# The last pair of experts inside the loop instead of in a copy of its code

**Profiler page.** The page is one execution under the profiler, slowest core; times in us unless marked ns, Lnnn a source line. Parts: engine busy times, 40 slices in busy tenths (PEclk is TensorE's granted clock), DMA queues, the critical chain, the costliest instruction groups (busy, mean ns, idle before and its releaser), DMA issues.

```text
span 644.0 us, 12062 instructions
## 1 busy us (share of the span) xinstructions
PE 552.7 (86%) x3567; PEld 491.3 (76%) x3568; DVE 329.6 (51%) x812; ACT 323.0 (50%) x646; POOL 229.5 (36%) x258
## 2 busy tenths in 40 slices
PE   4897868799999989897776439999999999999991
PEld 2466558799999889865666328898989889889881
DVE  2574826266556635264864673455453544453530
ACT  3493435166466636337675223456454555544530
POOL 3300174154554503347000013354454445354441
PEclk9896679699999979989796558999999999999997
DMA  8923052234444323352024005344452445253221
GB/s 277 373 82 130 10 171 58 94 94 167 161 132 151 105 92 136 109 171 91 33 67 163 1 18 157 98 106 106 106 159 45 120 106 151 39 163 48 34 40 21
DMA packets 51091, 70.59 MB, mean 110 GB/s; under 512 B 6832, under 2 KB 42928, under 8 KB 51056
## 3 DMA queue, kind: packets, MB, share of 16 engines
q1 hardware_dynamic: 40352, 50.04, 23.7%
q0 software_dynamic: 10704, 20.10, 14.4%
HBM read 49.80 MB, written 20.33 MB: 109 GB/s over the span
## 4 chain that ended last, share of the span: by engine, by line
PE 68%; DVE 12%; issue 7%; ACT 5%; DMA 3%; POOL 1%; SPq 1%; DVEq 1%; POOLq 0%; ACTq 0%
PE PA L1413 23%; PE PD L1413 19%; PE PC L1413 8%; PE PC L1282 4%; PE PC L1575 3%; PE PD L1282 3%; PE PB L1276 2%; PE PA L1282 2%; DVE ys L990 1%; DVE wlo L1096 1%; ACT xn L587 1%; PE PB L1425 1%; DVE stats L860 1%; DMA xg<-xn_rows,row_x 1%; PE PB L1557 1%
## 5 line engine op out<-in xcount | busy, mean ns | idle before, releaser
L1413 PE MATMUL PD<-whi,hhi 128*128 128x256 f32 x420 | 123.3, 294 | 0.0
L1413 PE MATMUL PD<-wlo,hhi 128*128 128x256 f32 x420 | 119.3, 284 | 0.0
L1413 PE MATMUL PD<-whi,hlo 128*128 128x256 f32 x420 | 119.3, 284 | 0.0
L541 POOL DMA_INDIRECT out<-ys,row_o x35 | 55.8, 1595 | 105.3 <-DVE ys L1233 105.0
L1413 PEld LDWEIGHTS PD<-wlo,hhi 128*128 128x128 f32 x420 | 80.9, 193 | 0.0
L1413 PEld LDWEIGHTS PD<-whi,hlo 128*128 128x128 f32 x420 | 80.8, 192 | 0.0
L1413 PEld LDWEIGHTS PD<-whi,hhi 128*128 128x128 f32 x420 | 80.7, 192 | 0.1
L818 ACT ACTIVATE hhi<-PC 128x512 fp32r<-128x512 f32 x70 | 38.0, 595 | 67.7 <-PE PC L1575 67.7
L521 POOL DMA_INDIRECT xg<-xn_rows,row_x x38 | 39.3, 1035 | 89.9 <-DVEq L974 72.3
L466 POOL DMA_INDIRECT xg<-xn_rows,row_x x40 | 41.0, 1024 | 80.0 <-DVEq L974 46.6
L473 POOL DMA_INDIRECT y_rows<-ys,row_y x40 | 42.1, 1054 | 75.9 <-ACT ys L677 70.2
(11 more groups left out here) (233 smaller groups left out, 1307.2 us busy)
## 6 DMA issues: line engine op xcount, KB each, us to landing
raw<-w SPq DMA_DIRECT2D x16, 1024.0 KB
raw<-L_ffn_W_in SPq DMA_DIRECT2D x8, 1024.0 KB
raw<-L_ffn_W_out SPq DMA_DIRECT2D x8, 512.0 KB
y_rows<-ys SPq DMA_DIRECT2D x8, 512.0 KB, 8.3
xn_rows<-xn SPq DMA_DIRECT2D x8, 512.0 KB, 3.5
xs<-x SPq DMA_DIRECT2D x4, 512.0 KB, 6.5
cx<-ctx SPq DMA_DIRECT2D x4, 512.0 KB, 6.9
ys<-y_rows SPq DMA_DIRECT2D x4, 512.0 KB, 4.4
```

The costliest lines, as they stand in the source:

```text
L541: pool.indirect_dma_start(out, bass.IndirectOffsetOnAxis(ap=row_o[:, j:j + 1], axis=0), ys[:, j % 2, :], None, compute_op=ALU.add).then_in ...
L1413: mm = pe.matmul(dst, a[k], b[k], start=(first and k == 0 and a is lhs_hi and b is rhs_hi), stop=(last and k == n - 1 and a is lhs_lo))
```

**Timings so far.**

| | before |
|---|---|
| median of 3 runs | 644.23 us (641.95 to 648.24) |
| profiled execution | 645.89 us, its span 644.0 us |
| TensorE matmul busy | 552.7 us (86%) |
| VectorE busy | 329.6 us (51%) |
| ScalarE busy | 323.0 us (50%) |
| GpSimd busy | 229.5 us (36%) |
| mean granted TensorE clock | 0.909 |
| share of "issue" in the chain that ended last | 7% |

**Computes.**

```python
# L0 experts: 2048 tokens, H=256, E=8 experts, K=2, F=512, capacity C=640
logits = xf @ Wg; probs = softmax(logits); top_vals, top_idx = top_k(probs, 2)
loc = place of the token in its expert;  keep = loc < C
buf[e, loc] = xf of the kept tokens;     inp = buf[:, :C]
hid = einsum('ech,ehf->ecf', inp, W_in); a, g = split(hid, 2)
hid = gelu(a) * g
out_e = einsum('ecf,efh->ech', hid, W_out)
y = sum over the 2 choices of out_e[e, loc] * gate
x = x + tanh(g_ffn[0]) * y
# then L1: masked causal attention with q, k, v from x and ctx, then 8 experts with silu
```

**Patch.** TensorE's loop now runs four turns, and `expert0` always turns the rows of the next expert. After expert 7 that is a ninth one, which no product uses. Its rows are gathered by GpSimd with the row numbers of expert 0 (`e % E`), and VectorE gives the count that TensorE waits for ahead of the third group. The loops of ScalarE and VectorE stay as they are.

```diff
@@ GpSimd, gather0
-                        ap=row_x[:, e * CT + t:e * CT + t + 1], axis=0)).then_inc(g0_in[s], 16)
+                        ap=row_x[:, e % E * CT + t:e % E * CT + t + 1], axis=0)).then_inc(g0_in[s], 16)
@@ GpSimd, main
             for e in range(E):
-                if e + 2 < E:
+                if e + 2 <= E:
                     pool.wait_ge(xt0_done, (e + 1) * PAIRS)
                     gather0(e + 2, behind=e)
                 scatter0(e)
@@ VectorE
             hid0(E - 1)
+            dve.sem_inc(xt0_lo, PAIRS)
@@ TensorE
-            def expert0(i, par, e, more=True):
+            def expert0(i, par, e):
                 def run(width):
                     hid0(e, width)
                     out0(par, e, width, [0])
-                    if more:
-                        xt0(i + par, 1 - par, e + 1, 0)
-                        xt0(i + par, 1 - par, e + 1, 1)
+                    xt0(i + par, 1 - par, e + 1, 0)
+                    xt0(i + par, 1 - par, e + 1, 1)
                     out0(par, e, width, [1, 2])
-                    if more:
-                        xt0(i + par, 1 - par, e + 1, 2)
+                    xt0(i + par, 1 - par, e + 1, 2)
                     out0(par, e, width, range(3, CT))
...
-            with pe.Fori(0, E // 2 - 1) as i:
+            with pe.Fori(0, E // 2) as i:
                 for par in range(2):
                     expert0(i, par, i * 2 + par)
-            for par in range(2):
-                expert0(E // 2 - 1, par, E - 2 + par, more=par == 0)
```

**Predicted.** The prediction took TensorE to set the pace, busy almost without a gap through the experts. Its sum was 644.2 - 5.8 (gap and slow matmuls) + 1.1 (transposes) + 3 (way out) = 642.5 us, between 638.5 and 646.5.

**Effect.** New time over old: 0.9887, so faster.

The changed kernel takes 637.48 us (median of 6 runs, 636.02 to 639.53) against 644.58 us for the kernel before (median of 6, 641.95 to 648.24). The ratio is 0.9887, with a 95% interval of 0.9857 to 0.9917: 7 us faster. The prediction was 642.5 us, with a range from 638.5 to 646.5 us. The experiments further down are compared with 643.89 us, the median of 13 runs of the kernel before.

The account below looks back on a forecast made before the run.

Parts of the forecast that it names:

- Gap ahead of expert 6: TensorE entering the last pair: 3.90 us gap should cost like the loop's way back, 0.49 us; 3.4 us saved.
- Slow matmuls behind that gap: First two steps of expert 6, 2.90 and 2.36 us against 1.44 later, at a lower clock: 2.4 us saved.
- Turned rows of the ninth expert: In expert 7, eight and two added transposes, 0.87 and 0.22 us on the chain: 1.1 us added.
- five extra gathers: Issued during expert 6, when GpSimd is mostly idle; nothing counted, about 3 us of waiting in the slower case.
- The way out of the loop: End of expert 7, into code behind the loop: 2.6 us of gap and perhaps 1 us lower clock; 3 us likeliest.

**Why the prediction was wrong.**

The prediction said 642.5 us, and the kernel took 637.48. It had the gain at expert 6 right and the sign of the change at the end of expert 7 wrong. The main cause of the gain is that TensorE no longer jumps over code that it has never run, neither into expert 6 nor out of expert 7. Where the last pair was put back into a copy, and all the rest of the change was kept, the kernel took 647.45 us, 0.4% more than the kernel before.

- **Gap ahead of expert 6: right.** Expected to go from 3.90 to about 0.5 us, since it reaches code that has run already. It went to 0.44 us, so 3.5 us were saved.
- **Slow matmuls behind that gap: right.** Expected were 2.4 us. The first two steps went from 5.26 to 3.13 us, so 2.1 us were saved, with the granted clock at 1.00 (2.4 GHz) instead of 0.51 (nearly all of it at 1.2 GHz).
- **Turned rows of the ninth expert: right.** Expected were 1.1 us. The ten transposes took 0.87 and 0.22 us on the chain. Nothing waited for the five extra gathers: GpSimd had issued the last by 232.2 us, and the transposes came at 256.42 us.
- **The way out of the loop: wrong, and this is the step that failed.** The prediction took the 3.90 us at expert 6 for the price of leaving a loop into new code. It therefore let 3 us come back at the end of expert 7. In fact the 1.33 us of gap that stood there went to nothing, and the first context product went from 5.41 to 3.72 us because the clock no longer fell. That is 3.0 us saved where 3 were to be paid, an error of 6 us.

The trace of the kernel before already spoke against that price. Ahead of expert 1, in the middle of the loop's first turn, there is a gap of the same kind with slow steps behind it, and TensorE does not leave a loop there:

```profile
117.36 4.39 issue
121.74 2.92 PE PA L1413 x12
124.67 2.56 PE PC L1413 x12
```

With the last term corrected the sum from the rows is 3.5 + 2.1 - 1.1 + 3.0 = 7.5 us, and the ratio of 0.9887 is 7.3 us of 644.58. The median of after lies 7.1 us below that of before. The interval of the ratio leaves room for 5.4 to 9.2 us, so the agreement does not show each term.

What makes the gap was shown with two other forms of the copied pair. With only the branches that the data take, TensorE ran from the loop straight into new code without a gap, and the kernel took 636.66 us. With the two branches swapped, the gap ahead of expert 6 fell from 3.90 to 0.21 us, and one of 2.59 us came up ahead of expert 7, now the one reached by a jump. That kernel ran once, with 636.92 us. So it is neither the end of a loop nor new code as such, but a jump over a branch of a hundred and more matmuls that has not run. Among the experts of the kernel before, that happened three times: ahead of expert 1 (4.39 us), ahead of expert 6 (3.90 us) and behind expert 7 (1.33 us). In the changed kernel the first is left, with 4.46 us. The jump behind expert 7 is made there too, but over the branch that experts 1 and 5 have run, and it is free. Expert 2 fits too: TensorE jumped over a branch that expert 0 had run, into one that had not run, and stood for 0.49 us. What sets the size of a gap stays open. A jump over two such branches cost 4.39 us in one place and 2.59 in another, and the one ahead of expert 6 cost 3.90 us in the kernel before and 4.97 with the pair put back.

That the gap is the wait for instructions is my reading: the profile calls it only "issue". The instruction queue supports it. The kernel before:

```profile
q8 instruction: 19, 0.31, 0.2%
```

and the kernel after:

```profile
q8 instruction: 14, 0.23, 0.2%
```

(packets, MB, share). The kernel after has one more turn and no copy, and 5 packets fewer. So the copy was about 5 packets, and the fourth turn added none: instructions of the loop are not fetched anew in each turn. The kernel whose copy had no unused branches moved 17 packets. The Trainium skill says in "Runtime: NRT & Kernel Launch", under "Instruction fetch mechanics", that fetching ahead is sequential and that a taken branch to a target outside what is held forces a fetch that execution waits for. The trace agrees for the jumps over new branches, with 3.90 us at expert 6. The same section gives TensorE an instruction memory of 128 KiB beside its sentence on a window of two pages. The trace goes with the larger: the loop's body, about as long as the copy with its 0.08 MB, was run again from the top with gaps of at most 0.49 us.

Two things in the profiled executions are not explained by these steps. In the kernel before, TensorE stood idle in four experts of width 256 for 0.29 to 0.35 us ahead of the seventh step, for example in expert 4:

```profile
194.72 0.39 PE L1413 MATMUL PA<-xhi,whi 128*128 128x256 f32 x1 [0.29 <-issue]
```

No other of the five kernels shows these, also not the two that keep the loop of the kernel before and change only the copied pair. With the time lost around them they are over 2 us of the 8.5 us between the two profiled spans. Their cause stays open, and so does whether other executions of the kernel before have them. And the lead of the kernel after, 10.3 us at the fourth turned context, is 8.5 us at the end. Some 0.7 us of that go in one group of 24 matmuls, which took 3.67 us in the kernel after and 2.94 in the kernel before; the rest was not traced to a place.

**What to carry to other kernels.**

Look at "issue" gaps of an engine with long code, and ask for each which unrun code the engine jumped over to get there. Such a gap costs twice on TensorE, once itself and once at the lower clock behind it (at expert 6, 3.5 and 2.1 us). Prefer to run existing loop code once more, even with a little useless work (1.1 us here); where a copy is needed, put the branch that is taken most often where the engine runs into it without a jump, and ask the same of the jump behind the last one.

**What the runs showed of the hardware that I had not expected.**

- TensorE leaves a loop of about 0.08 MB of code into code that it has never run with no measurable gap (copied pair without branches: the next matmul came at once), and the loop's end in the changed kernel cost nothing either.
- A short gap can be dear: 1.33 us of issue, and 1.11 us of waiting for ScalarE shortly behind it, left the granted clock at 0.69 for 5.5 us. With the same 1.11 us and no gap ahead of it the clock stayed at 1.00. With 1.58 us of gap (the pair put back into a copy) the product took 6.73 us instead of 3.72, at a granted clock of 0.55.
- At either level the pace of the 128x256 matmuls was steady, about 213 ns from start to start behind the gap and 120 ns at full clock. The Trainium skill, in "TensorE: Matmul & The Clock Gate", under "Wait — 56ns, not 53.3ns?", gives N divided by the clock, with 2.5 ns more at 2.4 GHz. For 256 columns that is an estimate of 213 and 109 ns: the slow pace agrees. The fast one is 11 ns longer here, and the measurement decides.
